# Low rank product in two bank pairs, tile 1's chunks placed later, attention norms in two parts

### What does this kernel compute?

```python
x = x + layernorm(attention(layernorm(x)))      # 16 heads; 4 sink keys and a window of 512 keys
x = x + layernorm(ffn(layernorm(x)))

def bitlinear(x, w):
    scale = clip(mean(abs(w), axis=1), 1e-5)
    return x @ (clip(round(w / scale), -1, 1) * scale).T

def ffn(x):                                      # dim 1024, hidden 4096, rank 16
    h = bitlinear(x, w_fc) + gate * (x @ v.T @ fast_b.T @ u.T)
    r = maximum(h, 0)
    return bitlinear(r * r, w_proj)
```

### Which lines change?

Odd units' low rank product goes to `pjp` instead of `xp`. At the start the second product is issued before the last turn of tile 0, and the norm of subtile 3 is split around the first cut. Tile 1's turned rows are copied by ScalarE first in step 33 instead of last in step 34. Of tile 1's chunks, 16 instead of 12 are placed in steps 37 to 47 (before: 36 to 46), the next four in 49, 51, 53 and 55; the last 12 stay where they were in the order. The slots of units 49 to 63 are dealt out anew so that slot 4 is free after unit 40. On VectorE an attention norm now does its statistics in one place and applies them after the next square or in the second half of a projection step, without waiting in between; `attend_end` is the place.

```diff
-NRING9 = 58
-SLOT = [n % NSLOT if n < NRING9 else (6, 7, 8, 0, 1, 2)[n - NRING9]
-        for n in range(NUNIT)]
+SLOT = [n % NSLOT for n in range(49)] + [5, 6, 7, 8, 0, 1, 2, 3,
+                                         6, 7, 8, 0, 1, 2, 3]
 SUMS = [[u for u in range(8, NUNIT)
-         if u - (8 if u < NRING9 else 6) == n] for n in range(NUNIT)]
+         if u - (8 if u < 49 else 7 if u < 57 else 6) == n] for n in range(NUNIT)]
 for c in range(24):
-    CHUNKS[36 + 11 * c // 12 if c < 12 else 35 + c if c < 20 else 36 + c
+    CHUNKS[37 + 11 * c // 16 if c < 16 else 17 + 2 * c if c < 20 else 36 + c
            ].append(c)
-PLACE = {12: 49, 16: 50, 20: 58, 24: 63}
+PLACE = {12: 40, 16: 49, 20: 57, 24: 63}
@@ TensorE
-                if i == NSUB + 3:
+                if i == NSUB:
                     te.wait_ge(v_lr, NFU)
...
                 te.wait_ge(a_ut, g + 1)
+                if n > 1:
+                    te.wait_ge(v_lr, n - 1)
                 for half in range(2):
-                    if n > 0:
-                        te.wait_ge(v_lr, n)
-                    te.matmul(xh[half], uTs[0:16, c:c + 128],
+                    te.matmul((xh, pjb)[n % 2][half], uTs[0:16, c:c + 128],
...
             turn(2)
+            low_rank(1)
             turn(3)
-            low_rank(1)
@@ ScalarE
             ut_copy(0)
+            rstd1(3)
             turned(2)
-            rstd1(3)
...
             for n in range(NUNIT):
+                if n == HCN + 1:
+                    for i in range(NSUB, 2 * NSUB):
+                        turned(i)
                 for hc in CHUNKS[n - 1] if n > 0 else ():
                     second(hc)
...
                     relu(0, n - 3)
                     square(0, n - 3)
-                if n == HCN + 2:
-                    for i in range(NSUB, 2 * NSUB):
-                        turned(i)
@@ VectorE
-                        xp[:], ALU.is_lt, ALU.subtract).then_inc(v_lr, 1)
+                        (xp, pjp)[n % 2][:], ALU.is_lt,
+                        ALU.subtract).then_inc(v_lr, 1)
...
                 ve.bn_aggr(amv[0:n, 2 * g:2 * g + 2],
                            ast6[0:n, :]).then_inc(v_lst, 1)
-                ve.wait_ge(a_lrs, g + 1)
...
                 stats(g, lrow[0:n, :])
+
+            def ln_end(g):
+                n = GROWS[g]
+                ve.wait_ge(a_lrs, g + 1)
                 if g > 0:
                     ve.wait_ge(p_lt, g)
                 ve.tensor_scalar(lnb[0:n, :], lrow[0:n, :],
...
-            def residual(k, y, x):
+            def residual(k, y):
...
                 stats(g, y)
+
+            def residual_end(k, y, x):
+                n = y.shape[0]
+                g = NG + k
+                ve.wait_ge(a_lrs, g + 1)
                 settled(ve.tensor_scalar(y, y, amv[0:n, 2 * g:2 * g + 1],
...
             def attend_end(t):
                 q, s = divmod(t - T_QUAD, QSTEPS)
-                if 0 <= q < 4 and s in STEP_S:
+                if 0 <= t < NG:
+                    ln_end(t)
+                elif 0 <= q < 4 and s in STEP_S:
                     weights_of(4 * q + STEP_S[s])
+                elif t == T_NORM:
+                    residual_end(0, yA, xA)
+                elif t == T_NORM + 1:
+                    residual_end(1, yB[:], xB)
...
-            norm1(3)
+            stats1(3)
             cut(0)
+            apply1(3)
             cut(1)
```

More of the change, by code:

```diff
@@ L1494, in attend @@
                 elif t == T_NORM:
-                    residual(0, yA, xA)
+                    residual(0, yA)
                 elif t == T_NORM + 1:
-                    residual(1, yB[:], xB)
+                    residual(1, yB[:])
             stats1(0)
```

### What did one profiled run look like?

The page is one execution under the profiler, slowest core; times in us unless marked ns, Lnnn a source line. Parts: engine busy times, 40 slices in busy tenths (PEclk is TensorE's granted clock), DMA queues, the critical chain, the costliest instruction groups (busy, mean ns, idle before and its releaser), DMA issues.

```text
span 1085.6 us, 15004 instructions; the slowest of 8 cores (1078.3 to 1085.6 us)
## 1 busy us (share of the span) xinstructions
PE 1007.6 (93%) x4933; PEld 457.8 (42%) x4933; DVE 564.8 (52%) x817; ACT 362.4 (33%) x697; POOL 40.3 (4%) x97
## 2 busy tenths in 40 slices
PE   2789767999999899999999999999999989999997
PEld 1233233444444344544544444445444444444443
DVE  3877968744654553553445344633445354544333
ACT  4688787531002431134211341123310232014200
POOL 0101112000000000000000000000000000000000
PEclk9998889999999999999999999999999999999999
DMA  8799779841453314620445134522144301311021
GB/s 267 178 259 265 201 200 217 188 105 59 142 158 93 99 48 107 162 51 7 74 111 125 46 45 79 154 59 65 46 110 136 78 21 30 114 51 40 1 72 45
DMA packets 106223, 116.93 MB, mean 108 GB/s; under 512 B 82317, under 2 KB 82573, under 8 KB 106148
## 3 DMA queue, kind: packets, MB, share of 16 engines
q1 hardware_dynamic: 102180, 103.64, 36.9%
q0 software_dynamic: 3728, 12.25, 5.9%
q10 hardware_dynamic: 240, 0.07, 0.0%
HBM read 87.79 MB, written 17.31 MB: 97 GB/s over the span
## 4 chain that ended last, share of the span: by engine, by line
PE 81%; DVE 5%; DMA 5%; issue 4%; ACT 3%; SPq 1%; POOL 0%; ACTq 0%; DVEq 0%; POOLq 0%
PE pjp L635 37%; PE fcb L618 30%; PE pjp L618 3%; DVE below L1393 1%; PE xp L781 1%; PE xp L635 1%; PE xp L744 1%; PE pt L618 1%; PE fcb L635 1%; ACT rpp L1012 1%; PE xp L681 1%; DMA lrow<-ctx 1%; ACT absd L1052 1%; DMA stg<-wfc 1%; DMA r<-v 1%
## 5 line engine op out<-in xcount | busy, mean ns | idle before, releaser
L618 PE MATMUL fcb<-xnT,Sfc 128*128 128x512 bf16 x1792 | 408.0, 385 | 9.9 <-DVE r L1369 9.4
L635 PE MATMUL pjp<-Spj,r 128*128 128x512 fp8e4 x1664 | 366.8, 380 | 1.7 <-DVE r2b L1369 1.7
L618 PEld LDWEIGHTS fcb<-xnT,Sfc 128*128 128x128 bf16 x1792 | 172.2, 99 | 226.0 <-issue 34.4
L1369 DVE TENSOR_TENSOR r<-fcb,rpp 128x512 bf16<-128x512 f32 x192 | 131.3, 690 | 217.9 <-ACT rpp L1012 217.7
L635 PEld LDWEIGHTS pjp<-Spj,r 128*128 128x128 bf16 x1664 | 160.8, 98 | 195.9 <-issue 7.3
L1012 ACT ACTIVATE rpp<-fcb,hsc 128x512 f32<-128x512 f32 x192 | 130.4, 686 | 210.1 <-PE fcb L618 201.1
L975 ACT ACTIVATE lv<-mv,cvecs 128x1 f32<-128x1 f32 x64 | 18.8, 293 | 286.2 <-DVE mv L1342 206.5
L1332 DVE TENSOR_TENSOR xy<-pjp,oscb 128x512 f32<-128x512 f32 x60 | 41.3, 689 | 132.4 <-PE pjp L635 132.4
L635 PE MATMUL pjp<-Spj,r2b 128*128 128x512 fp8e4 x256 | 55.4, 379 | 0.0
L1337 DVE BATCH_NORM_STATS2 s<-xy 128x6 f32<-128x512 f32 x64 | 44.4, 694 | 9.4 <-DVE xy L1332 6.1
L618 PE MATMUL pjp<-xnT,Sfc 128*128 128x512 bf16 x176 | 41.9, 388 | 7.0 <-ACT xnT L992 3.7
(11 more groups left out here) (166 smaller groups left out, 681.5 us busy)
## 6 DMA issues: line engine op xcount, KB each, us to landing
out<-xy SPq DMA_DIRECT2D x32, 512.0 KB, 2.9
xy<-x SPq DMA_DIRECT2D x31, 512.0 KB, 4.5
xs<-x SPq DMA_DIRECT2D x25, 512.0 KB, 4.6
xy<-wfc SPq DMA_DIRECT2D x16, 512.0 KB, 5.8
xy<-wpj SPq DMA_DIRECT2D x15, 512.0 KB, 5.3
stg<-wfc SPq DMA_DIRECT2D x10, 512.0 KB, 6.4
stg<-wpj SPq DMA_DIRECT2D x9, 512.0 KB, 5.4
xs<-wpj SPq DMA_DIRECT2D x8, 512.0 KB, 5.0
```

Of the source, the lines that this page charges most:

```text
L618: mm = te.matmul(bank, s_fc[:, dci * HF + hc * 128:dci * HF + hc * 128 + 128], xnT[:, dci * TT:(dci + 1) * TT], start=(dci == 0), stop=(dc ...
L635: mm = te.matmul(dst, squares(j)[:, hc * TT + s * 128: hc * TT + s * 128 + 128], spj_even[:, hc // 2, hc % 2, half * 512:half * 512 + 512] ...
L1369: ve.tensor_tensor(squares(j)[:, hc * TT:(hc + 1) * TT], bank, rpp[n % 2][:], ALU.mult).then_inc(v_r2, 1)
```

### How fast was the old version?

| what | value |
|---|---|
| time, median of 3 runs | 1091.73 us (1087.86 to 1093.29) |
| time of the profiled execution | 1087.22 us |
| its span, slowest core (7) | 1085.6 us |
| its cores | 1078.3 to 1085.6 us |
| mean granted TensorE clock of the dies | 0.988, 0.985 |
| TensorE matmul busy | 1007.6 us (93%) |
| VectorE busy | 564.8 us (52%) |
| ScalarE busy | 362.4 us (33%) |
| TensorE busy, 27 to 190 us | 125.9 of 163 us |
| TensorE busy, 190 to 244 us | 54.0 of 54 us |
| TensorE busy, 333 to 388 us | 49.7 of 55 us |

### Faster or slower?

The kernel needs nearly the same time, 0.36% less.

The changed kernel took 1088.89 us (median of 17 runs) against 1091.73 us (17 runs): 0.9964 of the time before, 95% interval 0.9947 to 0.9981. That is 3.9 us less by the ratio.

A forecast was written before the change was run, and what follows sets the result against it. The prediction took TensorE in lockstep with VectorE to bound the W_fc build, and TensorE alone the full part of W_proj's. Gains of 2 + 5 + 1 = 8 us gave 1084 us from 1091.7; range 1076 to 1091 us.

The forecast's parts named there:

- the split of the six layer norms brings "nearly nothing": Attention layer norms: rstd still precedes the next relu, which the next square needs, so only the applying moves away: nearly nothing.
- TensorE's 9.4 us of waits for VectorE's squares: Third stretch: TensorE waited 9.4 us for VectorE's squares, 8 times, as often as there are attention norms.
- The build of W_proj, taken at 5 us: Second stretch, 154 to 250.02 us: 6.9 us less in its full part, 2 us taken off, leaving 5 us.
- the full stretch: W_proj build, 188.55 to 250.02 us, TensorE alone: 20 chunks and 16 early pieces, 62.3 us; 6.9 us less after.
- The 2 us taken off for denser chunks: W_proj build: four extra chunks load ScalarE and VectorE, TensorE runs closer behind cuts of units 57 to 60; costs 2 us.
- the feared delay of units 40 to 47: W_proj build: denser chunks delay abs sums, loads and cuts; early projection starts some 10 us later, 1094 us; 0.08 for slower.
- the earlier copy does not start tile 1 sooner: W_proj build: turned rows copied earlier only swap places with the last relus, so tile 1 starts at about 154 us.
- The low rank product in two bank pairs, taken at 2 us: W_fc build: VectorE's product wait, 3.5 us over 16 units, perhaps 7 over 32, mostly hidden by other work; 2 us counted.
- TensorE's 14.1 us of waits there were not for the taking: W_fc build: TensorE's 14.1 us of waits at the low rank product are a symptom of a slower VectorE.
- The two residual norms, taken at 1 us: Residual norms: with the applying off the way, about 1 us gained for the two.
- The sum: Whole kernel: 2 + 5 + 1 = 8 us, from 1091.7 to 1084 us; 0.62 faster by over 0.5%, 0.3 within.

### Why was the prediction right in its range and wrong in its sum?

The main cause of the measured outcome, 3.9 us less, is that a gain and a loss nearly cancel: placing tile 1's chunks anew makes the kernel 7.6 us faster alone (0.993, interval 0.9902 to 0.9957), and splitting the attention norms makes it 5.5 us slower alone (1.005, interval 1.0028 to 1.0073), because it holds the single buffer of the context rows longer and so delays every next load. With the six layer norms put back in one piece the changed kernel took 0.9893 of the time before; with the split kept and a second buffer for the rows, 0.9888. The full change took 0.9964.

- **That the split of the six layer norms brings "nearly nothing": this step failed.** It cost 6.9 us in the hidden stage of tile 2 (62.8 to 69.7 us, mean of the cores). The reasoning about ScalarE was right as far as it went: rstd stands ahead of the next relu, so the square is not freed. But TensorE's 9.4 us of waits for VectorE's squares were read only as the time of the norm itself. The prediction left out who waits for the applying: GpSimd starts the load of the next context rows behind it, into the one buffer `lrow`. On core 0 the loop applying, load (4.0 us), statistics, rstd, applying took 8.3 us before, with 7.4 us of TensorE's own work beside it, and 10.1 us after. VectorE's wait for the rows rose from 1.1 to 5.3 us there.
- **The size of that loss.** TensorE's six waits for VectorE's squares rose from 4.9 to 10.0 us (means of the cores), about 5 us of the 6.9. The rest fits a dip of the clock. All cores had a granted clock of 1.00 between 322 and 405 us before; seven of the eight had 0.96 to 0.98 after; 0.02 of 83 us is 1.7 us. With the norms split alone six of eight cores had such a dip, with the second buffer none; with the layer norms whole it was rare, but there (two cores with the low rank product alone, one with tile 1 one step later). The timeline of TensorE, core 0 after, shows the place:

```profile
364.08 1.89 PE L617 MATMUL fcb<-xnT,Sfc 128*128 128x512 bf16 x8 [2.57 <-DVE r L1368]
...
373.94 3.41 PE L617 MATMUL fcb<-xnT,Sfc 128*128 128x512 bf16 x8 [2.34 <-DVE r L1368]
```

  The same eight matmuls take 1.89 us at 2.4 GHz and 3.41 us at 1.2 GHz. On this core the fall came with the third wait of over 2.3 us in a row, on core 2 at the first such wait, of 3.91 us (eight matmuls in 3.57 us), and core 4, with four waits of 2.2 to 2.9 us, had none; there the six waits went from 4.1 to 10.6 us. The Trainium skill, "TensorE: Matmul & The Clock Gate", section "What's actually happening", says that the throttled state is the default and that activity releases it. The trace agrees as far as it goes: on core 0 the clock fell in a wait, and after eight slow matmuls the next 24 of the hidden chunks took 5.34 us, as before the fall.
- **The build of W_proj, taken at 5 us: right in direction, too small, and for partly wrong reasons.** New places of the chunks, new slots and the earlier copy alone gave 7.6 us. The count of chunks was off: 14 chunks, not 12, stood ahead of the early projection before. So the full stretch held 18 chunks and not 20, and it lost 2 x 1.73 = 3.5 us and not 6.9 us. In the traces the stretch from the first to the last early piece went from 46.3 to 42.3 us. The 2 us taken off for denser chunks did not show, nor did the feared delay of units 40 to 47 (10 us later, 1094 us). What was missed is the other half: VectorE no longer idles 8 us ahead of unit 39's cut, behind a square that waits for tile 1 to begin. Unit 39 is cut 7.5 us earlier and unit 47, where the early projection waits, 3.0 us earlier. Moving tile 1 one step later, at the old density and with the old slots, gave 0.9956 (0.9928 to 0.9985) by itself.
- **That the earlier copy does not start tile 1 sooner: right.** Tile 1's first matmul came at 151.7 us against 152.1 us (means), and on core 7 TensorE's wait for the last relu grew from 5.2 to 8.8 us in exchange for the 3.7 us that it had waited for the copy.
- **The low rank product in two bank pairs, taken at 2 us: the size is not contradicted, the mechanism is.** Alone it took 0.9987 (0.997 to 1.0004), about 1.4 us, which is not clear of nothing. That TensorE's 14.1 us of waits there were not for the taking was right: they fell to 3.6 us, while the waits for GpSimd's `usd` rose from 7.8 to 15.0 us. But the 2 us were to come out of VectorE's wait for the product, and this wait did not shrink: 7.0 us before and 7.6 us after on core 7, 4.0 and 8.5 us as means of the cores. If the part gained anything, it was in another way, perhaps by the earlier start (first unit cut at 26.7 us instead of 30.0 us); that is not shown.
- **The two residual norms, taken at 1 us: right.** The hidden stage of tile 6, where they are worked, became 1.3 us shorter.
- **The sum.** 1.4 + 7.6 - 5.5 = 3.5 us by the parts measured alone, against 3.9 us for the whole (the 5.5 us hold the gain of the residual norms). The prediction had 2 + 5 + 1 = 8 us, 1084 us; 0.9964 of 1091.7 us is 1087.8 us. That is within 0.5% of before, to which it had given 0.3, and not the gain of over 0.5% to which it had given 0.62. The measured time lay inside the range of 1076 to 1091 us by luck: the range was wide, and a missed loss of 6 to 7 us met a gain understated by about 2 us.

### What carries over to other kernels?

Before an operation is moved later on an engine, ask who is released by it, and follow that one round: here the reader of a single buffer let the next load go, in a loop of 8.3 us beside 7.4 us of matmuls, so a delay of 1.4 us and what lay around it was paid again in turn after turn. Here a second buffer took the whole loss away (0.9888 against 0.9964). The Trainium skill, "DMA: Bandwidth & Descriptors", section "Rules for kernel authors", advises to issue a load early and wait for it late; the run with two buffers agrees (TensorE's waits 3.4 us instead of 8.4 to 11.0 us). And when work of two tiles shares one engine's order, look for the first piece of the new tile: placed one step too early, it held up the old one by 8 us here.

### What did the runs show of the hardware?

The load of 128 rows of 4 KB by GpSimd's queue took a median of 3.9 us from issue to landing on core 0, before and after, with about 0.5 us ahead of it from release to issue. The core's 16 DMA engines were busy 23 to 31% of the time between 322 and 405 us, but 73% while such a load ran (core 0 after, 355.1 to 359.3 us, 178 GB/s) and 26% until the next one (359.3 to 365.2 us). So the DMA engines had time left over; what set the pace was that a load could not begin before the applying. Whether one load would be shorter beside less other traffic is not shown.

TensorE waits of 2.3 to 3.9 us in the hidden stage of tile 2 were in most cores followed by a fall of the clock from 2.4 to 1.2 GHz for a few matmuls, eight in 3.41 instead of 1.89 us. It was not regular: a single wait of 2.23 us was followed by it on one core of the kernel with the low rank product alone (eight matmuls in 3.55 us), while core 4 after the change had four waits of 2.2 to 2.9 us and kept 2.4 GHz.
